# Three small index tables of the expert stage of an audio-tower kernel, padded to 64 bytes per partition

## The chip, the cores and the metric

The kernel runs on one core of a Trainium2 chip. The metric is the device time of one execution in microseconds (us). The number quoted for a kernel is the median of several executions. Five engines work side by side, each on its own queue of instructions: PE (TensorE: matmuls, with the loads of stationary operands shown as a separate row, PEld), DVE (VectorE), ACT (ScalarE), POOL (GpSimd) and SP (SyncE, which here only issues DMAs). They wait for each other on semaphores. Operands lie in on-chip memory, which has 128 partitions; a tensor has the same byte offset in every partition. PE writes its results into a separate memory, PSUM, which this change doesn't touch.

## The reference, cut to what matters

128 sequences of 375 frames become 128 x 23 = 2944 tokens of 512 values. After a tokeniser and one attention layer comes a feed-forward layer with one shared expert and 8 routed ones, of which every token uses two:

```python
scores = softmax(xf @ gate_w)                        # xf: 2944 x 512, after a layer norm
_, sel = top_k(scores + expert_bias, 2)
top_scores = take_along_axis(scores, sel, axis=1)
order = argsort(sel.reshape(-1), stable=True)        # (token, choice) pairs sorted by expert
token_idx = order // 2
routed_in = xf[token_idx] * top_scores.reshape(-1)[order][:, None]
h = silu(ragged_dot(routed_in, w1, counts)) * ragged_dot(routed_in, w3, counts)   # 448 inner values
routed_out = ragged_dot(h, w2, counts)
out = silu(xf @ sw1) * (xf @ sw3) @ sw2              # the shared expert
out = out.at[token_idx].add(routed_out)
```

All values are float32. The kernel computes a product of float32 matrices as three passes: each operand is split into a high part, which is what TensorE's fp32r type keeps, and the low part that is left, and it adds high x high, high x low and low x high.

## The kernel before, in words

Four stages run one after another: the tokeniser, attention, routing together with the shared expert, and the routed experts. The change is in the last, `run_experts`.

The pairs (token, choice) have been sorted into slots in device memory. There are 30 blocks of 256 slots (two halves of 128), each belonging to one expert. The table has two words for each slot: the row of its token and its score. For one block the stage does this:

- SP loads the expert's weights in four parts c of 128 rows (L1751, L1754) into `eraw` and `eraw2`. ACT copies them into the high tensors `ew13_hi` and `ew2_hi` (L1831, L1839, L1840), and DVE subtracts to get `ew13_lo` and `ew2_lo` (L1949, L1950).
- POOL loads the block's part of the table into `entry` (L1771), and gathers the 256 rows into `gathered` by an indirect DMA for each half (L1780). It copies the row numbers into `dest` (L1789), adding the zeros of `none`.
- DVE multiplies the rows by their scores (L1959). PE transposes them into PSUM (L1908), ACT takes the high part into `ext_hi` (L1844), and DVE puts the low part into `ext_lo` (L1964).
- PE forms gate and up values in four groups m (L1898). Groups 0, 1 and 2 have 24 matmuls each, group 3 has 12: 84 in all. The moving operand is a 128 x 256 piece of `ext_hi` or `ext_lo`, the stationary one a 128 x 128 piece of the weights.
- For each m, ACT takes silu of the gate (L1850, into `egated`), DVE multiplies it by the up values (L1969, into `ehidden`), ACT takes the high part (L1856, `ehid_hi`), DVE the low part (L1975, `ehid_lo`).
- PE multiplies by w2 (L1919, L1920, L1924): 22 matmuls with a moving 128 x 512 piece of the weights and a stationary piece of `ehid_hi` or `ehid_lo`. ACT copies the result to `y` (L1862), and POOL adds y's rows to the output by an indirect DMA for each half (L1805).

Every engine runs one written-out order over the blocks. In one step of it, the block called rear is multiplied, the next one (front) has its weights split and its rows transposed, and the one after that (after) is loaded and gathered. PE's order in a step is: gate and up of rear, transposes of front, w2 products of rear. ACT's order for each m is: silu of rear, the casts of part m + 1 of front's weights, the high part of the inner values; then the high part of front's rows; then part 0 of the weights of after; then y. DVE follows the same pattern, and its split of front's rows (L1964) stands behind the inner values of m = 3. PE's gate and up of the next block waits for that split:

```python
if m == 0:
    pe.wait_ge(turned_lo, HALVES * (r + 1))
```

Tensors are laid one behind another in each partition, and each starts at the next multiple of 32 bytes. In this order, the stage has `eraw`, `eraw2`, `ew13_hi`, `ew13_lo`, `ew2_hi`, `ew2_lo`, `entry`, `dest`, `none`, `gathered`, `ext_hi`, `ext_lo`, `egated`, `ehidden`, `ehid_hi`, `ehid_lo`, `y`, `eturnstile`. The sizes of the first six are multiples of 128 bytes, and they all start 64 bytes past a multiple of 128. So does `entry`.

Of the kernel before, what the change touches and what calls it, by code (L numbers as in the profile page):

```python
# [5 lines left out]
ALU = mybir.AluOpType  # L6
# [4 lines left out]
U32 = mybir.dt.uint32  # L11

P = 128
# [1653 lines left out]
def run_experts(nc, w1, w2, w3, ident, rows, table, expert_of, out, h_stored):  # L1667

    with ExitStack() as ctx:
        def sb(name, shape, dt=F32):  # L1670
            return ctx.enter_context(nc.sbuf_tensor(name, shape, dt))

        def sem(name):
            return ctx.enter_context(nc.semaphore(name))

        HALVES = SLOTS // P
# [4 lines left out]
        w13_lo = sb("ew13_lo", [P, 2, KC, 2 * HID], F32R)  # L1681
        w2_hi = sb("ew2_hi", [P, 2, MC, DIM], F32R)
        w2_lo = sb("ew2_lo", [P, 2, MC, DIM], F32R)
        entry = sb("entry", [P, 2, HALVES, 2], U32)
        dest = sb("dest", [P, 2, HALVES], U32)
        none = sb("none", [P, HALVES], U32)
        gathered = sb("gathered", [P, 2, HALVES, DIM])
        xt_hi = sb("ext_hi", [P, 2, KC, SLOTS], F32R)
        xt_lo = sb("ext_lo", [P, 2, KC, SLOTS], F32R)
# [14 lines left out]
        turnstile_set = sem("turnstile_set")  # L1704
# [14 lines left out]
        dest_ready = sem("dest_ready")  # L1719
# [5 lines left out]
        def steps(eng, step):  # L1725


            def three(u, i):
                step(*(earlier(u, i, n, BTURNS, 2) for n in range(3)))
            run_steps(eng, BTURNS, 2, 2, three, peeled=2)  # L1730

        def count(at):
            return at[0] * 2 + at[1]

        def is_first(at, n=1):
            return isinstance(at[0], int) and count(at) < n
# [3 lines left out]
        @block.sync  # L1740
        def _(sp):
            def step(after, front, rear):
                if after:
                    f = count(after)
                    e = sp.value_load(expert_of[0:1, bass.ds(f, 1)], min_val=0, max_val=EXPERTS - 1)  # L1745
                    for c in range(KC):
                        if not is_first(after):

                            sp.wait_ge(w_lo_done, KC * (f - 1) + c + 1)
                        for at, w, cols in PARTS:  # L1750
                            sp.dma_start(raw[:, c, at:at + cols.stop - cols.start],  # L1751
                                         w13[w][bass.ds(e, 1), c * P:c * P + P, cols]
                                         .rearrange("a p n -> (a p) n")).then_inc(w_in[c], 16)
                        sp.dma_start(raw2[0:HCS[c], c, :], w2[bass.ds(e, 1), c * P:c * P + HCS[c], :]  # L1754
                                     .rearrange("a p n -> (a p) n")).then_inc(w_in[c], 16)
            steps(sp, step)

        @block.gpsimd
        def _(pool):
            pool.memset(turnstile[:], 0.0).then_inc(turnstile_set, 1)  # L1760
            pool.memset(none[:], 0).then_inc(turnstile_set, 1)
            pool.wait_ge(turnstile_set, 2)


            def gather(at):
                (u, i), n = at, count(at)
                if not is_first(at, 2):

                    pool.wait_ge(turned, HALVES * (n - 1))
                    pool.wait_ge(dest_ready, n - 1)  # L1770
                pool.dma_start(entry[:, i], table[bass.ds(n * SLOTS, SLOTS), :]  # L1771
                               .rearrange("(h p) w -> p h w", p=P)).then_inc(entry_in, 16)

                pool.wait_ge(entry_in, 16 * (n + 1))
                if not is_first(at):
                    pool.wait_ge(turnstile_set, n + 2)
                pool.tensor_tensor(turnstile[:, 0:1], turnstile[:, 1:2], turnstile[:, 1:2], ALU.mult)\
                    .then_inc(turnstile_set, 1)
                for half in range(HALVES):
                    pool.indirect_dma_start(out=gathered[:, i, half, :], out_offset=None, in_=rows[:, :],  # L1780
                                            in_offset=bass.IndirectOffsetOnAxis(ap=entry[:, i, half, 0:1], axis=0))\
                        .then_inc(gathered_in[i], 16)

            def keep_destinations(at):
                i, n = at[1], count(at)
                if not is_first(at, 2):

                    pool.wait_ge(y_added, 16 * HALVES * (n - 1))
                pool.tensor_tensor(dest[:, i, :], entry[:, i, :, 0], none[:], ALU.add).then_inc(dest_ready, 1)  # L1789

            def add_rows(at):
                i, n = at[1], count(at)
                if is_first(at):
                    pool.wait_ge(h_stored, 16 * TILES)
                else:

                    pool.wait_ge(y_added, 16 * HALVES * n)
                pool.wait_ge(dest_ready, n + 1)
                for half in range(HALVES):
                    pool.wait_ge(y_taken, HALVES * n + half + 1)  # L1800
                    if half or not is_first(at):
                        pool.wait_ge(rows_let_by, HALVES * n + half)
                    pool.tensor_tensor(turnstile[:, 2:3], turnstile[:, 1:2], turnstile[:, 1:2], ALU.mult)\
                        .then_inc(rows_let_by, 1)
                    pool.indirect_dma_start(out=out[:, :],  # L1805
                                            out_offset=bass.IndirectOffsetOnAxis(ap=dest[:, i, half:half + 1], axis=0),
                                            in_=y[:, half, :], in_offset=None, compute_op=ALU.add)\
                        .then_inc(y_added, 16)

            def step(after, front, rear):  # L1810
                if after:
                    gather(after)
                if front:
                    keep_destinations(front)
                if rear:
                    add_rows(rear)
            steps(pool, step)
            pool.wait_ge(y_added, 16 * HALVES * BLOCKS)
# [177 lines left out]
def build(nc, x, W, b, g1, b1, g2, b2, Wq, Wk, Wv, Wo, gate_w, w1, w2, w3, sw1, sw2, sw3, bias, out):  # L1996
    normed_t = nc.dram_tensor("normed_t", (WIN, P, 2, KC, WT), F32).ap()
    rows = nc.dram_tensor("rows", (TOK + SLOTS, DIM), F32).ap()
    table = nc.dram_tensor("table", (BLOCKS * SLOTS, 2), U32).ap()
    with ExitStack() as ctx:  # L2000
        ident = ctx.enter_context(nc.sbuf_tensor("ident", [P, P], F32))
        h_sb = ctx.enter_context(nc.sbuf_tensor("h_sb", [P, WIN * TPW, DIM], F32))
        constants(nc, ident)
        tokenise(nc, x, W, b, g1, b1, g2, b2, ident, h_sb, normed_t)
        attend(nc, Wq, Wk, Wv, Wo, ident, h_sb, normed_t)
        slots = ctx.enter_context(nc.sbuf_tensor("slots", [P, 2, TILES], U32))
        expert_of = ctx.enter_context(nc.sbuf_tensor("expert_of", [1, BLOCKS], U32))
        h_stored = ctx.enter_context(nc.semaphore("h_stored"))
        route_and_share(nc, gate_w, bias, sw1, sw2, sw3, ident, h_sb, normed_t, rows, table, slots, expert_of, out,
                        h_stored)  # L2010
        run_experts(nc, w1, w2, w3, ident, rows, table, expert_of, out, h_stored)
# [31 lines left out]
```

## Time and profile before

| | us |
|---|---|
| median of 3 runs | 1975.93 (1974.96 to 1977.76) |
| the profiled execution, its own time | 1976.42 |
| its span in the trace | 1974.8 |
| PE busy in the span | 1842.7 (93%) |
| DVE busy | 1323.4 (67%) |
| ACT busy | 1032.6 (52%) |
| POOL busy | 578.8 (29%) |
| matmuls of the expert stage, first start to last | 1471.81 to about 1963 |

An engine's busy time is the sum of its instructions. A matmul's duration in the trace includes its run through the array, so that neighbours overlap and the durations add up to more than the time they take; the pace of a row of matmuls is read from the distance between their starts. PEclk is the clock that PE was granted, as a share of 2.4 GHz. A row of the view in order of time gives start, duration, engine, line, operation, out<-in (the moving operand first for PE) and the shape; "x8" is a row of eight. A bracket at its end is the engine's idle time before it and what ended that.

### The profile page before, as it was taken

The numbers are of one execution on the slowest core, as the hardware profiler recorded it, in microseconds if no ns is written. First come the engines' busy times: TensorE is split into PE (matmuls) and PEld (weight loads), VectorE is DVE, ScalarE is ACT, GpSimd is POOL, SyncE is SP. The second block draws the span as 40 slices with busy tenths as digits, with TensorE's granted clock in tenths as the row PEclk, the third lists the DMA queues.
The fourth block names the chain that finished last, engine by engine and source line by source line (L and its number), as shares of the span: only waits on it lengthen the run. The fifth ranks groups of instructions, "written<-read, shape, count | busy, mean of one in ns | idle before, by whom it ended". The sixth has DMA issues, their size and how long they took to land. (4 is left out here: it accounts for less than half of the span.)

```text
span 1974.8 us, 35631 instructions
## 1 busy us (share of the span) xinstructions
PE 1842.7 (93%) x10925; PEld 1618.5 (82%) x10925; DVE 1323.4 (67%) x2679; ACT 1032.6 (52%) x2238; POOL 578.8 (29%) x910
## 2 busy tenths in 40 slices
PE   5999499999999999999999984999959999999997
PEld 4787378888888888888888874988949999999996
DVE  4998367777777767767767763455237777777774
ACT  3554255654655655655555553332136666666664
POOL 2555211111111111111111113110744444444442
PEclk9999699999999999999999986999979999999999
DMA  4343521221221221221221207572758888888883
GB/s 123 124 143 108 172 75 39 74 74 37 74 74 37 74 74 37 74 74 37 74 74 37 74 7 188 158 212 104 139 175 217 232 232 233 231 234 232 233 231 80
DMA packets 145518, 243.17 MB, mean 123 GB/s; under 512 B 43073, under 2 KB 96513, under 8 KB 140353
## 3 DMA queue, kind: packets, MB, share of 16 engines
q1 hardware_dynamic: 125840, 197.86, 32.1%
q0 software_dynamic: 19632, 44.75, 10.4%
q8 instruction: 23, 0.38, 0.1%
q14 instruction: 23, 0.18, 0.0%
HBM read 189.49 MB, written 53.06 MB: 123 GB/s over the span
## 5 line engine op out<-in xcount | busy, mean ns | idle before, releaser
L611 POOL TENSOR_TENSOR rs<-var,aminus_half 128x4 f32<-128x4 f32 (+2 forms) x128 | 154.8, 1210 | 792.9 <-DVE var L913 792.9
L746 PE MATMUL proj_ps<-aw_hi,hn 128*128 (+2 forms) x768 | 247.2, 404 | 20.0 <-DVE aw_lo L896 16.6
L746 PE MATMUL proj_ps<-aw_hi,o_t 128*128 (+3 forms) x768 | 247.6, 403 | 0.0
L1898 PE MATMUL egu_ps<-ext_hi,ew_hi 128*128 128x256 f32 x840 | 240.0, 286 | 5.8 <-DVE ext_lo L1964 4.9
L1898 PE MATMUL egu_ps<-ext_lo,ew_hi 128*128 128x256 f32 x840 | 237.7, 283 | 0.0
L1898 PE MATMUL egu_ps<-ext_hi,ew_lo 128*128 128x256 f32 x840 | 237.7, 283 | 0.0
L746 PE MATMUL kv_ps<-aw_hi,hn 128*92 (+1 forms) x1024 | 190.2, 284 | 4.5 <-DVE aw_lo L896 4.5
L1949 DVE TENSOR_TENSOR ew_lo<-eraw,ew_hi 128x896 fp32r<-128x896 f32 x120 | 131.1, 1092 | 80.3 <-ACT ew_hi L1840 80.3
L1898 PEld LDWEIGHTS egu_ps<-ext_hi,ew_hi 128*128 128x128 f32 x840 | 159.5, 190 | 17.7 <-issue 11.5
L746 PEld LDWEIGHTS proj_ps<-aw_hi,hn 128*128 128x128 f32 (+1 forms) x768 | 133.7, 187 | 43.3 <-issue 21.3
L746 PEld LDWEIGHTS proj_ps<-aw_hi,o_t 128*128 128x128 f32 (+1 forms) x768 | 136.7, 185 | 29.0
L1898 PEld LDWEIGHTS egu_ps<-ext_hi,ew_lo 128*128 128x128 f32 x840 | 158.6, 189 | 0.0
L1898 PEld LDWEIGHTS egu_ps<-ext_lo,ew_hi 128*128 128x128 f32 x840 | 158.6, 189 | 0.0
L746 PEld LDWEIGHTS kv_ps<-aw_hi,hn 128*92 128x92 f32 x1024 | 145.2, 159 | 10.4 <-DVE aw_lo L896 4.9
L746 PE MATMUL proj_ps<-aw_lo,hn 128*128 (+3 forms) x384 | 152.1, 396 | 0.0
L746 PE MATMUL proj_ps<-aw_lo,o_t 128*128 (+2 forms) x384 | 151.9, 396 | 0.0
L746 PE MATMUL kv_ps<-aw_lo,hn 128*92 (+1 forms) x512 | 143.2, 280 | 0.0
L635 ACT ACTIVATE e<-turn_ps,other_seq 92x92 f32<-92x92 f32 x512 | 128.0, 329 | 1.3 <-PE turn_ps L746 1.3
L1448 PE MATMUL gu_ps<-sxt,sw_hi 128*128 128x368 f32 x448 | 118.0, 338 | 9.1 <-DMA sxt<-normed_t 9.1
L1831 ACT CAST ew_hi<-eraw 128x896 fp32r<-128x896 f32 x120 | 112.7, 939 | 23.2 <-DMA eraw<-in_L_ffn_w 23.2
L910 DVE TENSOR_REDUCE ssq<-scratch 128x4 f32<-128x512 f32 (+2 forms) x128 | 87.3, 682 | 54.3 <-ACT scratch L656 52.3
L973 DVE TENSOR_TENSOR h_sb<-h_sb,proj_ps 128x512 f32 (+3 forms) x96 | 65.6, 683 | 74.2 <-PE proj_ps L746 74.2
(234 smaller groups left out, 4622.7 us busy)
## 6 DMA issues: line engine op xcount, KB each, us to landing
hn<-normed_t SPq DMA_DIRECT2D x32, 1472.0 KB, 6.9
eraw<-in_L_ffn_w SPq DMA_DIRECT2D x120, 224.0 KB, 3.5
eraw<-in_L_ffn_w SPq DMA_DIRECT2D x120, 192.0 KB, 3.7
eraw<-in_L_ffn_w SPq DMA_DIRECT2D x90, 256.0 KB
sxt<-normed_t SPq DMA_DIRECT2D x8, 1472.0 KB, 8.3
normed_t<-ht POOLq DMA_DIRECT2D x16, 512.0 KB, 3.9
normed_t<-fht SPq DMA_DIRECT2D x16, 512.0 KB, 4.9
xin<-in_x SPq DMA_DIRECT2D x16, 460.0 KB
```

Of the source, the lines that this page charges most:

```text
L611: pool.tensor_tensor(rs[0:R, s, :], var[0:R, s, :], minus_half[0:R, :], ALU.pow)\
L635: one = act.activation(*queries, ACT.Exp, bias=other_seq[:, j:j + 1], scale=float(HD) ** -0.5)
L746: mm = pe.matmul(out, lhs, rhs, start=start and n == 0, stop=stop and n == len(pairs) - 1)
L910: dve.tensor_reduce(ssq[0:R, s, :], squares[0:R, :].rearrange("p (h d) -> p h d", h=REP), AX.X, ALU.add).then_inc(summed, 1)
L973: dve.tensor_tensor(tile, tile, proj_ps[0:R, (j + 1) % 2, :], ALU.subtract).then_inc(h_added, 1)
L1448: mm = pe.matmul(gu_ps[:, m % 2, k, 0:WT], lhs, rhs, start=c == 0 and q == 0, stop=c == KC - 1 and q == 2)
L1831: act.copy(w13_hi[:, i, c], raw[:, c]).then_inc(w_hi_done, 1)
L1898: mm = pe.matmul(gu_ps[:, m, k, :], lhs, rhs[:, i, c, :], start=c == 0 and q == 0, stop=c == KC - 1 and q == 2)
L1949: dve.tensor_tensor(w13_lo[:, i, c], raw[:, c], w13_hi[:, i, c].bitcast(F32), ALU.subtract)
```

## The change

The three tables get 16 words in each partition, and the code works on views of their first words:

```diff
-        entry = sb("entry", [P, 2, HALVES, 2], U32)
-        dest = sb("dest", [P, 2, HALVES], U32)
-        none = sb("none", [P, HALVES], U32)
+        entry = sb("entry", [P, 16], U32)[:, 0:4 * HALVES].rearrange("p (a h w) -> p a h w", a=2, h=HALVES)
+        dest = sb("dest", [P, 16], U32)[:, 0:2 * HALVES].rearrange("p (a h) -> p a h", a=2)
+        none = sb("none", [P, 16], U32)[:, 0:HALVES]
         gathered = sb("gathered", [P, 2, HALVES, DIM])
...
-            pool.memset(none[:], 0).then_inc(turnstile_set, 1)
+            pool.memset(none, 0).then_inc(turnstile_set, 1)
...
-                pool.tensor_tensor(dest[:, i, :], entry[:, i, :, 0], none[:], ALU.add).then_inc(dest_ready, 1)
+                pool.tensor_tensor(dest[:, i, :], entry[:, i, :, 0], none, ALU.add).then_inc(dest_ready, 1)
```

Before, the tables hold 32, 16 and 8 bytes, and with the rounding to 32 they take 96. Now they take 64 each, 192 together. All that lies behind them moves up by 96 bytes: `gathered`, `ext_hi`, `ext_lo`, `egated`, `ehidden`, `ehid_hi`, `ehid_lo` and `y` start at a multiple of 128 bytes, where they started 32 bytes past one. `eraw` to `ew2_lo` stay where they are, 64 bytes past a multiple of 128. No instruction, DMA or wait is added, removed or put elsewhere in its queue.

## Rows read from the trace of the kernel before

**Rows 1.** Busy time by stretch; columns: us, busy time of each engine, clock, DMA share, GB/s:

```profile
1538.75:1702.52 163.77, 163.41 (x1140) 150.14 (x1141) 117.05 (x200) 110.38 (x211) 79.22 (x90) 1.00 0.86 232
```

**Rows 2.** The chain that ended last, from 1400 us on, shares by engine and line:

```profile
by line: PE egu_ps L1898 54.0%; PE ey_ps L1924 22.0%; PE ext_ps L1908 4.4%; PE ey_ps L1919 2.4%; PE ey_ps L1920 2.4%; DMA eraw<-in_L_ffn_w 1.0%; SPq L1751 0.9%; issue 0.6%; POOL out_dram L1805 0.5%; SPq L1754 0.3%; DVE ext_lo L1964 0.2%; DV
```

**Rows 3.** Order of time, one block's turn: ACT, DVE, and PE at the block's edge:

```profile
1727.78 0.38 ACT L1850 ACTIVATE egated<-egu_ps 128x256 f32<-128x256 f32 x1 [0.84 <-PE egu_ps L1898]
...
1731.91 0.41 DVE L1975 TENSOR_TENSOR ehid_lo<-ehidden,ehid_hi 128x256 fp32r<-128x256 f32 x1
...
1732.25 0.41 DVE L1969 TENSOR_TENSOR ehidden<-egu_ps,egated 64x256 f32<-64x256 f32 x1
...
1732.69 0.41 ACT L1856 CAST ehid_hi<-ehidden 64x256 fp32r<-64x256 f32 x1 [1.71 <-DVE ehidden L1969]
...
1733.12 1.07 ACT L1844 CAST ext_hi<-ext_ps 128x512 fp32r<-128x512 f32 x2
...
1733.74 1.29 DVE L1964 TENSOR_TENSOR ext_lo<-ext_ps,ext_hi 128x512 fp32r<-128x512 f32 x2 [0.19 <-ACT ext_hi L1844]
...
1734.82 0.39 PE L1920 MATMUL ey_ps<-ew_lo,ehid_hi 128*128 128x512 f32 x1
...
1735.27 0.38 PE L1898 MATMUL egu_ps<-ext_hi,ew_hi 128*128 128x256 f32 x1
```

**Rows 4.** Order of time, PE: gate and up from its second matmul (83), start of w2:

```profile
1718.50 0.39 PE L1920 MATMUL ey_ps<-ew_lo,ehid_hi 128*128 128x512 f32 x1
...
1718.84 0.38 PE L1898 MATMUL egu_ps<-ext_hi,ew_hi 128*128 128x256 f32 x1
...
1719.06 0.28 PE L1898 MATMUL egu_ps<-ext_hi,ew_lo 128*128 128x256 f32 x1
...
1729.02 1.03 PE L1908 MATMUL ext_ps<-ident,gathered 128*128 128x128 f32 x8
...
1730.13 0.40 PE L1924 MATMUL ey_ps<-ew_hi,ehid_lo 128*128 128x512 f32 x1
```

**Rows 5.** Order of time, PE in attention: starts of 12 kv_ps, 3 o_ps, the next:

```profile
599.67 0.40 PE L746 MATMUL kv_ps<-aw_hi,hn 128*92 x2
...
601.08 0.33 PE L746 MATMUL o_ps<-p_hi,v 92*128 92x368 f32 x1
...
601.58 0.40 PE L746 MATMUL proj_ps<-aw_hi,o_t 128*128 x1
```

**Rows 6.** Order of time, PE: 23 starts in the tokeniser, 20 in shared w2:

```profile
158.57 0.39 PE L325 MATMUL acc<-w_hi,xt_lo 128*128 128x512 f32 x1
...
163.85 0.26 PE L309 MATMUL xt_ps<-ident,xin 112*128 112x112 f32 x1
...
1373.82 0.39 PE L1468 MATMUL y_ps<-sw_hi,hid_lo 128*128 128x512 f32 x1
...
1378.45 0.39 PE L1464 MATMUL y_ps<-sw_lo,hid_hi 128*112 128x512 f32 x1
```

**Rows 7.** Order of time, PE: shared gate and up, 23 starts and 12 starts:

```profile
1273.29 0.33 PE L1448 MATMUL gu_ps<-sxt,sw_lo 128*128 128x368 f32 x1
...
1277.12 0.60 PE L1420 MATMUL fht_ps<-ident,norm 128*128 128x128 f32 x4
...
1427.50 0.50 PE L1448 MATMUL gu_ps<-sxt,sw_hi 128*128 128x368 f32 x2
...
1429.53 0.50 PE L1448 MATMUL gu_ps<-sxt,sw_hi 128*128 128x368 f32 x2
```

**Rows 8.** DVE's groups by line and shape: busy us, mean ns | idle before:

```profile
L1950 DVE TENSOR_TENSOR ew_lo<-eraw,ew_hi 128x512 fp32r<-128x512 f32 x90 | 61.6, 684 | 0.0
...
L1975 DVE TENSOR_TENSOR ehid_lo<-ehidden,ehid_hi 128x256 fp32r<-128x256 f32 x90 | 37.4, 415 | 1.4 <-ACT ehid_hi L1856 1.4
...
L1522 DVE TENSOR_TENSOR hid_lo<-hidden,hid_hi 128x368 fp32r<-128x368 f32 x24 | 13.0, 540 | 8.2 <-ACT hid_hi L1378 7.9
```

**Rows 9.** DMA queues and issues, 1530 to 1930 us: packets, MB, share; us to landing:

```profile
q0 software_dynamic: 11697, 25.49, 31.9%
...
gathered<-rows,entry POOLq DMA_INDIRECT x50, 4.8
```

**Rows 10.** Order of time, POOL: the last indirect DMA:

```profile
1966.31 1.56 POOL L1805 DMA_INDIRECT out_dram<-y,dest  x1 [0.16 <-issue]
```

## The prediction

> **What bounds the kernel now.** I read the busy time by stretch first. Ten blocks of the expert stage take 163.77 us [rows 1], 16.38 us each; the clock stands at its upper level all through, and PE is busy for 163.41 of them, DVE for 117, ACT for 110. All 30 blocks and their edges make some 500 us of the span, and nothing ahead of them is touched, so only this stage can change. The chain of waits says the same: from 1400 us on PE's two products carry 81% of it, gathers none, and DVE's `ext_lo` only 0.2% [rows 2].
>
> That last figure hides something, and the order of time shows it. At a block's edge the last w2 matmul starts at 1734.82; at w2's pace of 0.2345 us (below) the next could start at 1735.06, but it starts at 1735.27, which is 0.24 us after the second `ext_lo` ends (1733.74 + 1.29 = 1735.03) [rows 3]. At the edge before, it is 1718.50 + 0.2345 = 1718.74 against 1718.84 [rows 4]. So PE waits for DVE in each turn, by 0.21 and 0.10 us in turn, and both paths are long by nearly the same amount. The chain that closes the loop is: 72 gate and up matmuls (m = 0 to 2), then ACT's silu of m = 2 at 1727.78, the casts and splits of ACT and DVE, `ext_hi`, `ext_lo`, and the next block's first matmul at 1735.27, 7.49 us later [rows 3]. PE's other work (12 matmuls, transposes, w2) runs beside these 7.49 us and ends 0.10 to 0.21 us too early to matter.
>
> **The change part by part.** It removes and adds no instruction, DMA or wait. Three things could differ: PE's pace on moved operands, the durations of ACT and DVE on them, and the DMA packets of `gathered` and `y`.
>
> Gate and up. From the second matmul to the transposes 83 take 1729.02 - 1719.06 = 9.96 us, 120.0 ns each [rows 4]; 256 columns at 2.4 GHz would be 106.7. The moving operand sits 32 bytes past a multiple of 128, and will sit on one. The stationary weights stay 64 past. Is the gap of 13 ns due to the start? By allocation kv_ps moves 256 columns that begin at a multiple of 128 and takes (601.08 - 599.67)/12 = 117.5 ns, with 92 stationary columns in place of 128 [rows 5]. With 368 columns, o_ps starts 32 or 96 past and takes (601.58 - 601.08)/3 = 167 ns [rows 5]; the shared expert's gu_ps starts at 0 or 64 past and takes (1277.12 - 1273.29)/23 = 166.5 in one run and (1429.53 - 1427.50)/12 = 169.2 in another [rows 7]. So a start at 32 is no slower there than a start at 0, and every run is some 8 to 13% above its columns at the clock. I take 0. The bounds are kv_ps below, 2.5 ns less for each, and the spread of gu_ps above, 1.6% or 1.95 ns more. 72 matmuls in each of 30 blocks stand on the chain: 2160 x -2.5 ns = -5.4 us to 2160 x 1.95 ns = +4.2 us.
>
> The w2 products. Here the stationary operand moves from 32 past to 0. They take (1734.82 - 1730.13)/20 = 234.5 ns [rows 3, 4]. Twins with stationary operands at 0 or 64 take (163.85 - 158.57)/23 = 229.6 in the tokeniser and (1378.45 - 1373.82)/20 = 231.5 in the shared expert [rows 6]. A gain of 3 to 4.9 ns on 22 matmuls is 0.07 to 0.11 us a block, and all of it goes into PE's wait for `ext_lo`, since what is late next is already the later one. Only the last block has no such wait: 0.1 us at most. A loss has 0.10 to 0.21 us of cover in each block, 4.5 ns a matmul at the tighter edge. I count 0.
>
> ACT and DVE. On the chain after silu stand `ehid_lo` 0.41, `ehidden` 0.41, `ehid_hi` 0.41, two `ext_hi` 1.07 and two `ext_lo` 1.29 [rows 3], 3.6 us that read or write moved tensors. DVE's split of 256 values takes 415 ns with all operands 32 past. The shared expert's 368 values, all on multiples of 128, take 540, and 512 values at 64 past take 684 [rows 8]. The last two give 1.0 ns a value, so 256 would take 540 - 112 x 1.0 = 428 at such starts. The moved ones are thus 13 ns or 3% below that line; an aligned start shows no gain. I take 0. Bounds: 3% of 3.6 us is 0.11 us a block, over 29 edges +3.2 us; below, the gain ends where PE itself is the later one, 0.10 and 0.21 us in turn, 29 x 0.155 = -4.5 us. ACT's parts go with DVE's.
>
> DMA. A packet of POOL's queue takes 0.319 x 400 us x 16 engines / 11697 = 0.175 us, and a gather lands 4.8 us after its issue [rows 9], with no place in the chain [rows 2]. The scatter is in the way only at the end: the last one is issued at 1966.31, 8.5 us before the span ends [rows 10]. Its 128 rows are 8 packets an engine, 1.4 us; a tenth more or less is 0.14 us for each half, so +-0.3 us, and I take 0.
>
> Here the Trainium skill (DMA: Bandwidth & Descriptors, "How a descriptor splits into AXI transactions") speaks against the change: reads go by stretches that begin at multiples of 256 bytes, and a start off such a multiple pays for what is fetched below it. By allocation `y` starts 32 past a multiple of 256 now and 128 past after. By the page, a row of 2048 bytes then costs 68 beats in place of 65. The estimate from that page is 5% of 1.4 us for each half, +0.14 us in all, inside the bound above. No row here shows packets by their start.
>
> The sum is 0 against the profiled execution's 1976.42 us (span 1974.8 and 1.6 around it). That execution stands 0.5 us above the median of 1975.93, the runs spread from 1974.96 to 1977.76, and I forecast the median: 1975.9. No change from it can be told within 0.2%, 3.95 us, that is from 1972.0 to 1979.9.
>
> **The rivals.**
>
> A, PE's start matters: gate and up falls to the pace of kv_ps. For it: the same 256 columns, the only such pair [rows 4, 5]. Against: kv_ps also has fewer stationary columns, and at 368 columns the start makes no difference [rows 5, 7]. It gives 1975.9 - 5.4 = 1970.5.
>
> B, the splits of ACT and DVE get shorter, and PE's wait goes. For it: the wait is there in each turn [rows 3, 4]. Against: rows 8. What is late next is PE's own w2 row, so it ends at 1975.9 - 4.5 = 1971.4.
>
> C, the other side: the beat of the long row of matmuls settles at another pace. It is a place where the same form ran at 166.5 and at 169.2 ns [rows 7]. Moved operands change how the reads of moving and stationary operands fall together. At 1.95 ns more on 2160 matmuls the time is 1975.9 + 4.2 = 1980.1. It decides from 3.95/2160 = 1.83 ns a matmul on; below that it can't be told. Against: all blocks keep one pace, with either buffer.
>
> D, the gap above 106.7 ns is due to the start, and goes whole: the time would fall by 2160 x 13.3 ns = 28.7 us, to 1947.2. Against: operands on multiples of 128 keep a gap of 7% and more [rows 5 to 7]. The Trainium skill (TensorE: Matmul & The Clock Gate, "Back-to-back issue gap") leaves an isolated matmul its columns over 2.4 GHz and 2.5 ns, by which estimate the time would be 1952.6; the traces here don't bear it out in these stages.
>
> That the tensors don't land where the text says is unlikely, since the sizes add up (96 bytes before, 192 after), and it would give the forecast's time.
>
> **How the numbers follow.** The forecast has 0.64. A has 0.15, B 0.06, D 0.03 and C 0.12. A, B and D are faster by over 0.2%, 0.24 together; C is slower, 0.12; the rest is within 0.2%. The likeliest case alone spans 1972.0 to 1979.9. The range reaches to A and C with the runs' spread: 1969.5 to 1980.5; outside it lie D and the far ends of A and C.
>
> **What would show it.** Right: gate and up still at 120 ns from start to start, ten blocks still in about 163.8 us, `ext_lo` still ending 0.24 us before the next block's first matmul at the long edge, DVE's 256-value split still near 415 ns; w2 may go to 230 ns with no effect. A shows as 117 to 118 ns and blocks of some 16.2 us, B as an unchanged pace with edges that close up, C as 122 ns. The prediction is wrong if ten blocks move by more than 1.3 us (a third of 3.95), or if the time moves with the stage unchanged.

## The result, and the profile after

The changed kernel takes 1966.21 us (median of 6 runs, 1964.79 to 1968.35) against 1976.01 us for the kernel before (6 runs, 1974.96 to 1977.76): a ratio of 0.9951, 95% interval 0.9938 to 0.9964. It is 9.8 us faster. The forecast was no change, and the time lies below the low end of its range.

The order of the instructions is the same on every engine. Ten blocks of the expert stage, from the first matmul of one to the first of the tenth after, in the busy time by stretch of the kernel after (the columns of [rows 1]), and below it the chain that ended last from 1400 us on (answering to [rows 2]):

```profile
1536.70:1696.30 159.60, 159.17 (x1143) 145.23 (x1144) 117.21 (x201) 110.70 (x212) 79.28 (x90) 1.00 0.88 239
```

```profile
by line: PE egu_ps L1898 52.8%; PE ey_ps L1924 22.0%; PE ext_ps L1908 5.1%; PE ey_ps L1920 2.4%; PE ey_ps L1919 2.4%; DMA eraw<-in_L_ffn_w 1.2%; SPq L1751 1.0%; issue 0.8%; POOL out_dram L1805 0.6%; SPq L1754 0.2%; DVE ext_lo L1964 0.2%; DV
```

Ten blocks take 159.60 us where they took 163.77: 0.42 us less for each, at the same granted clock. The chain still runs through PE, but gate and up's share (`egu_ps`) fell by 1.2 points. Where the time went is seen in order of time on PE (as in [rows 3, 4]; start, duration). One block, with the w2 matmuls on both sides of it:

```profile
1599.89 0.40 PE L1920 MATMUL ey_ps<-ew_lo,ehid_hi 128*128 128x512 f32 x1
1600.42 0.38 PE L1898 MATMUL egu_ps<-ext_hi,ew_hi 128*128 128x256 f32 x1
1600.64 0.28 PE L1898 MATMUL egu_ps<-ext_hi,ew_lo 128*128 128x256 f32 x1
...
1609.94 0.28 PE L1898 MATMUL egu_ps<-ext_lo,ew_hi 128*128 128x256 f32 x1
1610.17 1.09 PE L1908 MATMUL ext_ps<-ident,gathered 128*128 128x128 f32 x8
...
1611.33 0.39 PE L1924 MATMUL ey_ps<-ew_hi,ehid_lo 128*128 128x512 f32 x1
...
1615.91 0.40 PE L1920 MATMUL ey_ps<-ew_lo,ehid_hi 128*128 128x512 f32 x1
1616.30 0.38 PE L1898 MATMUL egu_ps<-ext_hi,ew_hi 128*128 128x256 f32 x1
```

From the second gate and up matmul to the last are 82 steps: (1609.94 - 1600.64)/82 = 113.4 ns each, where [rows 4] gave 120.0. w2 takes (1615.91 - 1611.33)/20 = 229.0 ns where it took 234.5. Not every block is that fast. Another one of the same execution:

```profile
1744.15 0.28 PE L1898 MATMUL egu_ps<-ext_hi,ew_lo 128*128 128x256 f32 x1
...
1753.81 0.28 PE L1898 MATMUL egu_ps<-ext_lo,ew_hi 128*128 128x256 f32 x1
```

That is 117.8 ns. Each block keeps one pace from end to end; after the first block, which runs partly at a lower granted clock (0.88 from 1470 to 1489 us), 22 of 29 run at 113.4 and 7 at 117.8, where all 29 ran at 120.0 before. With 72 matmuls of a block on the chain, that is 72 x (22 x 6.6 + 7 x 2.2) ns = 11.6 us. The profiled execution, the fastest of the six, has a span of 1963.1 us, 11.7 less than before. The stage itself, from the first matmul of its second block to the last of w2, before and after:

```profile
1489.58 0.38 PE L1898 MATMUL egu_ps<-ext_hi,ew_hi 128*128 128x256 f32 x1
...
1962.94 0.39 PE L1920 MATMUL ey_ps<-ew_lo,ehid_hi 128*128 128x512 f32 x1
```

```profile
1488.60 0.39 PE L1898 MATMUL egu_ps<-ext_hi,ew_hi 128*128 128x256 f32 x1
...
1950.91 0.39 PE L1920 MATMUL ey_ps<-ew_lo,ehid_hi 128*128 128x512 f32 x1
```

It takes 462.3 us where it took 473.4, 11.1 less.

The rest of the loop, as the prediction follows it, ACT and DVE in the same two turns (answering to [rows 3]):

```profile
1592.87 0.39 ACT L1850 ACTIVATE egated<-egu_ps 128x256 f32<-128x256 f32 x1 [0.68 <-PE egu_ps L1898]
...
1598.89 1.29 DVE L1964 TENSOR_TENSOR ext_lo<-ext_ps,ext_hi 128x512 fp32r<-128x512 f32 x2 [0.19 <-ACT ext_hi L1844]
...
1613.06 0.41 DVE L1975 TENSOR_TENSOR ehid_lo<-ehidden,ehid_hi 128x256 fp32r<-128x256 f32 x1
...
1614.26 1.07 ACT L1844 CAST ext_hi<-ext_ps 128x512 fp32r<-128x512 f32 x2
...
1614.88 1.29 DVE L1964 TENSOR_TENSOR ext_lo<-ext_ps,ext_hi 128x512 fp32r<-128x512 f32 x2 [0.20 <-ACT ext_hi L1844]
```

At the long edge `silu` of m = 2 to the next first matmul is 1600.42 - 1592.87 = 7.55 us (7.49 before). The second `ext_lo` ends at 1600.18 and 1616.17, 0.24 and 0.13 us ahead of the next block's first matmul. PE's wait there has grown: from 1599.89 + 0.229 = 1600.12 to 1600.42 are 0.30 us, and from 1615.91 + 0.229 = 1616.14 to 1616.30 are 0.16 (0.21 and 0.10 before). The groups by line and shape show no change on DVE [rows 8], and the DMA issues of 1530 to 1930 us show the gather landing 0.4 us later [rows 9], while the 224 KB loads of weights landed in 3.0 us in place of 3.5; neither shows among PE's waits there:

```profile
L1950 DVE TENSOR_TENSOR ew_lo<-eraw,ew_hi 128x512 fp32r<-128x512 f32 x90 | 61.7, 685 | 0.0
...
L1975 DVE TENSOR_TENSOR ehid_lo<-ehidden,ehid_hi 128x256 fp32r<-128x256 f32 x90 | 37.5, 417 | 1.4 <-ACT ehid_hi L1856 1.4
```

```profile
gathered<-rows,entry POOLq DMA_INDIRECT x50, 5.2
out_dram<-y,dest POOLq DMA_INDIRECT x50, 6.2
```

The scatter landed in 6.2 us before as well. So the whole gain is the pace of gate and up, on instructions whose count, shape and clock are unchanged. What sets that pace is what the experiments ask.

### The profile page after: what moved, and what is told of

Its sections match the earlier page's. It is cut to its first block and busy times, and to the rows that moved or that the text cites. A ratio compares the mean times of both kernels' runs of the same rounds, so it can differ in the third digit from the quotient of the medians.

```text
span 1963.1 us, 35631 instructions
## 1 busy us (share of the span) xinstructions
PE 1829.9 (93%) x10925; PEld 1605.0 (82%) x10925; DVE 1324.3 (67%) x2679; ACT 1031.9 (53%) x2238; POOL 580.1 (30%) x910
```

## Experiments

In each, small unused tiles are put between the expert stage's tiles (`sb` gives addresses in the order of its calls, 4 bytes a word), so only starts differ. All runs were timed against the kernel before on the same chip. The expectations name these theories. M: the start of the streamed (moving) operand decides, here the rows `ext_hi` and `ext_lo`. S: the stationary operand's start, or the tables themselves. W: the w2 half. R: the distance from the stationary operand's start to the streamed one's; R256 is R with this distance taken mod 256 bytes.

All results first. A distance is the start of the streamed operand less that of the stationary one, mod 256: rows less weights for gate and up, weights less inner values for w2. Paces are taken from start to start within each block's run of matmuls, over the 29 blocks after the first, with the number of blocks (for w2 the median block); "gain" is against the kernel before, timed beside it; "sum" is 72 matmuls x the blocks' differences to 120.0 ns.

| run | weights, rows, inner values start at (mod 256) | gate/up distance: ns (blocks) | w2 distance: ns | us | gain, us | sum, us |
|---|---|---|---|---|---|---|
| before | 192, 32, 32 | 96: 120.0 (29) | 160: 234.3 | 1976.0 | | |
| after | 192, 128, 128 | 192: 113.4 (22), 117.8 (7) | 64: 229.2 | 1966.2 | 9.8 | 11.6 |
| rows alone | 192, 128, 160 | 192: 113.4 (26), 117.8 (3) | 32: 233.3 | 1964.5 | 11.4 | 12.8 |
| all but the rows | 192, 160, 0 | 224: 118.3 (28), 120.0 (1) | 192: 233.3 | 1972.7 | 3.1 | 3.4 |
| all at 64 | 192, 64, 64 | 128: 118.7 (26), 120.0 (3) | 128: 232.8 | 1971.9 | 3.9 | 2.5 |
| weights too, at 32 | 32, 160, 160 | 128: 118.7 (28), 120.0 (1) | 128: 232.6 | 1973.1 | 2.8 | 2.7 |
| both 64 on | 0, 192, 192 | 192: 113.4 (22), 117.8 (7) | 64: 229.2 | 1964.0 | 12.7 | 11.6 |
| all at 0 | 0, 0, 0 | 0: 119.9 (29) | 0: 229.1 | 1975.8 | 0.9 | 0.1 |
| next 128 | 192, 0, 0 | 64: 117.8 (26), 113.3 (3) | 192: 233.4 | 1970.9 | 5.8 | 5.6 |
| next at 224 | 192, 224, 224 | 32: 116.7 (19), 117.8 (10) | 224: 232.9 | 1970.4 | 5.3 | 6.1 |
| next at 96 | 192, 96, 96 | 160: 118.7 (20), 117.3 (9) | 96: 233.3 | 1972.1 | 3.6 | 3.6 |
| weights alone | 96, 32, 32 | 192: 113.4 (15), 117.8 (14) | 64: 229.3 | 1965.7 | 10.7 | 9.4 |

The sum follows the gain within 2 us in every row. The stage's own length, read in each trace as above, follows it more closely: it is shorter than before by 11.1 us in the run after, then in the order of the table by 12.5, 3.3, 2.4, 2.4, 11.3, 0.3, 5.3, 5.8, 3.6 and 9.1, always within 0.6 us of the sum. With all 84 matmuls of a block on the chain the sum for the run after would be 13.5. The intervals of the ratios are about 0.1% (2 us) to either side in the runs near 0.998 and some 0.16% in those near 0.994.

One limit holds for the whole table. All tiles between weights and rows, and between rows and inner values, are multiples of 512 bytes but for the tables and pads. So the rows' distance is, up to such a multiple, the bytes of tables and pads ahead of the rows: 96 before, 192 after, 192 in the rows alone and the weights alone, 320 in the run called next 128, 416 in next at 96. Runs that agree mod 256 here agree mod 512 too, and what is said of 256 bytes below could hold of 512 as well.

**Which tensor: the rows alone, and all but the rows.**

```diff
+        sb("pad_a", [P, 24])
         xt_hi = sb("ext_hi", [P, 2, KC, SLOTS], F32R)
         xt_lo = sb("ext_lo", [P, 2, KC, SLOTS], F32R)
+        sb("pad_b", [P, 8])
         gated = sb("egated", [P, 2, SLOTS])
```

Expected of the rows alone (the tables as before):

> Of the change, only ext_hi and ext_lo move to a multiple of 128 bytes (96 bytes of padding ahead of them, 32 behind); the rest stays 32 bytes past one. Theory M (the start of PE's moving operand sets the pace of gate and up, and 72 of its 84 matmuls stand on the closed chain): gate and up at 113 to 118 ns a matmul as in the changed kernel, w2 still at 234 ns, ten blocks in 159 to 161 us, total about 1966 (ratio 0.995). Theory S (the stationary ehid operands or the tables and row buffers carry the gain): 120 ns, 1976, ratio 1.000. Theory W (half of it is the w2 products): 1970 to 1971.

Measured: 1964.46 us, 0.9941 (0.9925 to 0.9958). A block of it:

```profile
1618.40 0.28 PE L1900 MATMUL egu_ps<-ext_hi,ew_lo 128*128 128x256 f32 x1
...
1627.69 0.28 PE L1900 MATMUL egu_ps<-ext_lo,ew_hi 128*128 128x256 f32 x1
```

9.29/82 = 113.3 ns. The other half has the change's padded tables, and pads of 8 and 24 words at the same two places, which leave the rows 32 bytes past a multiple of 128:

> All of the change but ext_hi and ext_lo, which stay 32 bytes past a multiple of 128. Theory M: gate and up at 120 ns, w2 at 229 to 233 ns with its stationary operand moved, the gain of w2 goes into PE's wait for ext_lo at the block's edge, total 1975.5 to 1976 (ratio 1.000). Theory S: 113 to 118 ns and 1966. Theory W: 1971.

Measured: 1972.71 us, 0.9985 (0.9976 to 0.9995), gate and up at (1627.34 - 1617.63)/82 = 118.4 ns:

```profile
1617.63 0.28 PE L1900 MATMUL egu_ps<-ext_hi,ew_lo 128*128 128x256 f32 x1
...
1627.34 0.28 PE L1900 MATMUL egu_ps<-ext_lo,ew_hi 128*128 128x256 f32 x1
```

What follows: the gain sits in the two row tiles; the w2 half, the tables, `gathered` and `y` bring none that can be told: the second run's 3.1 us are its gate and up (3.4 by the sum). But the second run is no copy of before: its rows are again 32 bytes past a multiple of 128, at 160 in place of 32 mod 256, and its gate and up is 1.7 ns faster. That speaks against M as put here.

**How much alignment: all at 64, and the weights at 32.** The first pads 8 words ahead of `gathered`, the second 24 ahead of the raw weights and 8 ahead of `gathered`, both with the tables as before.

> 32 bytes of padding behind the tables: everything from gathered on starts 64 bytes past a multiple of 128, as the weights do. If a multiple of 64 is enough: 113 to 118 ns, 1966. If it has to be a multiple of 128: 118 to 120 ns, 1974 to 1976. If it is the distance between moving and stationary starts that counts, a multiple of 64 again is enough, with 1966.

> Padding ahead of the weights and behind the tables: weights and all moved tensors alike start 32 bytes past a multiple of 128. Theory M (the moving operand's own start counts): gate and up stays at 120 ns or more, w2, whose moving weights now start 32 past too, at 234 ns or more, total 1976 to 1982. Theory R (the distance between moving and stationary starts counts, and it is now a multiple of 128): 113 to 118 ns, 1966.

Measured: 1971.93 (0.9983, 0.9973 to 0.9992) and 1973.07 us (0.9987, 0.9978 to 0.9997). The rows start at 64 and at 160, weights at 192 and at 32; both have gate and up at 118.7 and w2 at 232.8 and 232.6. So a distance of 0 mod 128 is not the good one, as R first had it. M with 128 bytes needed, and an R whose good distance is another, both still fit.

**M against R: both moved by 64, and all at 0.**

```diff
+        sb("pad_a", [P, 16])
         raw = sb("eraw", [P, KC, 2 * HID])
...
+        sb("pad_b", [P, 16])
         gathered = sb("gathered", [P, 2, HALVES, DIM])
```

Both stand on the changed kernel; the first run has `pad_a` alone.

> The kernel after, with 64 more bytes in front of the experts' first raw weights: the weights (gate/up and w2) start at 0 mod 256 in place of 192, and everything from gathered on at 192 in place of 128; the distance from a gate/up weight's start to its rows' start stays as in the kernel after, both start 64 bytes later. Theory M (the rows, which stream as the moving operand, must start at a multiple of 128): rows now at 64 mod 128, as in the run with everything at 64, so gate/up 118 to 119 ns a matmul and 1972 us. Rival R (the distance between the starts of the two operands decides; 64 mod 128 is the good one): 113.4 ns in most blocks, 1964 to 1966 us, and w2 at 229 ns as in the kernel after.

> As the last, with another 64 bytes in front of gathered: weights and rows all start at multiples of 256. Theory M: rows at a multiple of 128, so 113.4 ns and 1964 to 1966 us. Rival R (distance 64 mod 128 is the good one): the distance is now 0, which gave 118.7 ns in the runs with everything at 64 and with everything at 32, so 118 to 119 ns and 1972 us.

Measured: 1964.02 (0.9934, 0.9918 to 0.9951) and 1975.80 us (0.9996, 0.9986 to 1.0005). PE in order of time, a block of the first:

```profile
1601.60 0.28 PE L1899 MATMUL egu_ps<-ext_hi,ew_lo 128*128 128x256 f32 x1
...
1610.90 0.28 PE L1899 MATMUL egu_ps<-ext_lo,ew_hi 128*128 128x256 f32 x1
```

and one of the second, with the first matmul's wait:

```profile
1602.92 0.38 PE L1900 MATMUL egu_ps<-ext_hi,ew_hi 128*128 128x256 f32 x1 [0.17 <-DVE ext_lo L1966]
1603.14 0.28 PE L1900 MATMUL egu_ps<-ext_hi,ew_lo 128*128 128x256 f32 x1
...
1612.97 0.28 PE L1900 MATMUL egu_ps<-ext_lo,ew_hi 128*128 128x256 f32 x1
```

9.30/82 = 113.4 ns with rows at 64 past a multiple of 128, and 9.83/82 = 119.9 with everything at a multiple of 256. M falls from both sides; and the run below with rows at 0 and weights at 192 has 117.8, so the rows' start alone doesn't set the pace. The second run settles a point of the prediction besides: w2 has its fast pace there (229.1 ns), gate and up its slow one, and the time does not move by what can be told. PE waits for `ext_lo` instead, as the first row says.

**Mod 128 or mod 256, and the other distances.** Pads of 32, 24 and 56 words ahead of `gathered`, on the changed kernel.

> The kernel after with 128 more bytes in front of gathered: rows at 0 mod 256 in place of 128, weights still at 192. Theory M (a multiple of 128 is enough) and rival R taken mod 128: 113.4 ns, 1964 to 1966 us. R taken mod 256 (a distance of 192 is good, one of 64 not), or M if the good starts are the odd multiples of 128: 118 ns, 1972 us. For w2, whose stationary inner values move from 128 to 0 mod 256: 233.3 ns, as in the run with all but the rows, if 256 bytes count there; 229 if only 128 do.

> The kernel after with 96 more bytes in front of gathered: rows and inner values start at 224 mod 256, the weights at 192. Theory R256 (the pace is set by the start of the streamed operand minus that of the stationary one, mod 256, whatever either start is by itself): the rows' distance is 32, w2's is 224; neither has been run, so gate/up lies between the 113.4 and 120.0 ns of the distances run so far, 1964 to 1976 us, and every steady block has one pace or two, none slower than 120.3. Rival A32 (an operand that starts at no multiple of 64 always costs): both operands' starts being off, 118 to 120 ns, 1971 to 1976 us. A pace near 113 would speak against A32, one above 121 against R256's bounds.

> As the last, with 224 bytes in place of 96: rows and inner values at 96 mod 256, weights at 192, so the rows' distance is 160 and w2's 96, the last two that are missing of the eight multiples of 32. Theory R256: between 113.4 and 120.0 ns, 1964 to 1976 us; if the pace went with the distance mod 128 it would equal that of the last run's 32. Rival A32: 118 to 120 ns, 1971 to 1976 us.

Measured: 1970.90 (0.9972, 0.9961 to 0.9983), 1970.42 (0.9972, 0.9961 to 0.9982) and 1972.11 us (0.9982, 0.9972 to 0.9991). With rows 128 bytes on, still at a multiple of 128, a block takes

```profile
1602.29 0.28 PE L1899 MATMUL egu_ps<-ext_hi,ew_lo 128*128 128x256 f32 x1
...
1611.95 0.28 PE L1899 MATMUL egu_ps<-ext_lo,ew_hi 128*128 128x256 f32 x1
```

117.8 ns, and w2 went to 233.4: the pace doesn't repeat every 128 bytes. Whether it repeats every 256 this run doesn't show. The last two runs lie within the paces of the others; one of them (116.7) is faster than the aligned run at 0, so starts off any multiple of 64 need not cost, as A32 had it.

**The proof the other way round: weights alone.** The change undone, 40 words ahead of the raw weights and 24 ahead of `gathered`:

> The change undone, and the experts' weights moved in its place: rows, inner values and all that the change moved start at 32 mod 256, as in the kernel before; the weights start at 96 in place of 192. Rows and inner values thus sit as far from a multiple of 128 as in the kernel before, and the weights now too; but the rows' distance from the weights is 192, and w2's from the inner values 64, as in the kernel after. Theory R256: gate/up at 113.4 ns in most blocks and 117.8 in the others, w2 at 229 ns, 1963 to 1967 us. Rival, the description's reading (what the change moved must start at a multiple of 128): 120 ns and 234 ns, 1976 us.

Measured: 1965.69 us, 0.9943 (0.9927 to 0.9960). A block:

```profile
1602.30 0.28 PE L1900 MATMUL egu_ps<-ext_hi,ew_lo 128*128 128x256 f32 x1
...
1611.61 0.28 PE L1900 MATMUL egu_ps<-ext_lo,ew_hi 128*128 128x256 f32 x1
```

113.5 ns. The whole gain is there without one operand at a multiple of 64. R holds at this distance from a third pair of starts, and the alignment that the change describes is not what it gained by.

**Carrying it to the attention stage.** First a control on top of the run with the rows alone: 24 words ahead of `q_t`.

> The run with the rows alone at a multiple of 128, and besides 96 bytes in front of the attention stage's turned queries: queries, keys and probabilities, which start at 32 and 160 mod 256, start at 128 and 0; inner strides of 1472 bytes keep half of the slices at 64 mod 128. Theory M says that the streamed probabilities (o_ps, 384 matmuls, 166 to 167 ns) and queries (384) gain up to 3 ns where they now start at a multiple of 128, at most 2 us in all: 1962.5 to 1964.5 us. Rival R: the distance from keys to queries and from values to probabilities is unchanged, so those keep their pace; only the second projection changes (stationary attention outputs move by 96 bytes, 1152 matmuls at 231 to 233 ns), by up to 3 ns either way: 1961 to 1967 us.

Measured: 1963.89 us, 0.9940 (0.9923 to 0.9956), the same as without. R was only partly borne out: queries by keys went from 167.8 to 168.6 ns, probabilities by values from 167.6 to 166.8, the denominators from 167.7 to 169.4, though the distance between their operands was kept; and keys and values moved from 117.6 to 117.2 without being touched. These runs are short and their stationary slices change place with each chunk; what sets their pace is open. Then the strides:

```diff
-        hn = sb("hn", [P, 2, 2, KC, WT], F32R)
+        hn = sb("hn", [P, 2, 2, KC, WT + 16], F32R)[:, :, :, :, 0:WT]
...
-        o_t = sb("o_t", [P, 2, REP, WT], F32R)
+        o_t = sb("o_t", [P, 2, REP, WT + 16], F32R)[:, :, :, 0:WT]
```

> The run with 96 bytes in front of the attention stage's queries, and besides both stationary operands of the attention's two projections (rows and attention outputs) laid out with an inner stride of 1536 bytes in place of 1472, so that each slice of them starts at the same place mod 256 as the 512 wide streamed weights: distance 0 for all 2304 matmuls of the two projections, where it was 0, 64, 128 and 192 in turn. Theory R256, carried over: w2's matmuls run at 229.1 ns at distance 0, the projections now at 231.4 and 232.5: 1152 x 2.3 + 1152 x 3.4 = 6.6 us less than that run, 1957 to 1958 us. Rival: the pace of w2's matmuls is a thing of the expert loop, or the attention stage is held by another engine or the copies that write these tiles: 1962 to 1966 us.

Measured: 1959.14 us, 0.9915 (0.9898 to 0.9931), faster than the changed kernel, whose interval ends at 0.9938. The second projection's twelve matmuls of one tile (a row marked x2 holds two), without the strides:

```profile
600.08 0.63 PE L747 MATMUL proj_ps<-aw_hi,o_t 128*128 x2
...
602.64 0.40 PE L747 MATMUL proj_ps<-aw_lo,o_t 128*128 x1
```

and with them:

```profile
601.55 0.62 PE L747 MATMUL proj_ps<-aw_hi,o_t 128*128 x2
...
604.06 0.40 PE L747 MATMUL proj_ps<-aw_lo,o_t 128*128 x1
```

11 steps: 2.56/11 = 232.7 ns, then 2.51/11 = 228.2. By the line's instructions (first and last start), without and with:

```profile
L747 PE MATMUL proj_ps<-aw_hi,hn x768: 387/394/767, 224.7 to 1157.2; 128*128 x120, 128*112 x60, 128*128 128x512 f32 x8, 128*112 128x512 f32 x4
L747 PE MATMUL proj_ps<-aw_hi,o_t x768: 387/397/629, 276.4 to 1195.8; 128*128 x120, 128*112 x60, 128*128 128x512 f32 x8, 128*112 128x512 f32 x4
```

```profile
L747 PE MATMUL proj_ps<-aw_hi,hn x768: 387/393/763, 227.2 to 1156.0; 128*128 x120, 128*112 x60, 128*128 128x512 f32 x8, 128*112 128x512 f32 x4
L747 PE MATMUL proj_ps<-aw_hi,o_t x768: 387/389/628, 279.4 to 1193.2; 128*128 x120, 128*112 x60, 128*128 128x512 f32 x8, 128*112 128x512 f32 x4
```

The stage runs from 227.2 to 1193.2 in place of 224.7 to 1195.8: 966.0 us, 5.1 less (6.6 expected). Over all their matmuls at the upper clock, first projections fell from 230.9 to 229.8 ns and second ones from 232.5 to 227.2 on tiles of 128 tokens; on the tiles of 112 tokens the second ones went from 232.1 to 233.0, which R does not explain. That the first projection starts 2.5 us later was not followed up. The two profiled executions differ by only 2.3 us in their spans: beside the later start, the one with strides has 7 expert blocks at 117.8 ns and the other 2, and its expert stage is 1.5 us longer.

These projections also give the one hint on the period. With the strides the first one's distance is 0 mod 512 and the second's 256. On tiles of 128 tokens both settle at the same step: the last four steps of a row of twelve in the first average 226.6 to 226.8 ns, all but the first step in the second 226.6 to 226.7. w2's last ten steps in the run with all at 0, whose distance is 256 mod 512 as well, average 227. That fits a period of 256 at this one distance and width.

## Why the prediction was wrong, point by point

- **What bounds the kernel: right.** The loop closes through 72 gate and up matmuls and 7.49 us behind them (now 7.55 at the long edge). Every row of the table fits 72 matmuls a block, within 0.6 us of the stage's length.
- **Gate and up, "I take 0": wrong, and this is the step that failed.** The term was 2160 x 0 with a bound of 2.5 ns below; it measured 6.6 ns in 22 blocks and 2.2 in 7, 11.6 us. The mistake was to take a start as a property of one operand. The twins were sorted by the streamed operand's start alone, and kv_ps, whose stationary slices begin at other places with each chunk and group of tokens, was made the lower bound. Sorted by distance, the expert loop's own paces range from 113.4 to 120.0 ns; of the rows of before, only the tokeniser's `acc` held one distance as steadily as gate and up and w2 do. It was a hint that the prediction passed over: by allocation its streamed weights start at 128 and each of its stationary slices at 64 mod 256, a distance of 64, and it ran at 229.6 ns [rows 6], the pace that w2 took up (229.2) when its own distance went from 160 to 64. Rival A had the direction, for a reason that fell (M), with 2.5 of the 6.6 ns; C looked at the two operands together, as R does, with the wrong sign, and that it is their reads that meet was not tested.
- **w2 at no effect: right.** It went to 229.2 ns, the wait for `ext_lo` grew by 0.06 to 0.09 us a block, and the run with all at 0 shows that pace alone to bring nothing that can be told; the rows alone bring the gain without it.
- **ACT and DVE at 0: right.** 417 against 415 ns for 256 values [rows 8], and B's closing edges did not appear. One reading behind it was loose: the shared expert's 368 values were taken to stand all on multiples of 128, but with 1472 bytes a group the middle one stands 64 past.
- **DMA at 0: right as far as seen.** The scatter landed in 6.2 us both times. The Trainium skill (DMA: Bandwidth & Descriptors, "How a descriptor splits into AXI transactions") was weighed for `y`; the run with the weights alone, which leaves `y` at 32, took 1965.69 us against the change's 1966.21, so nothing of a start's price for the scatter can be told here.
- **D, the whole gap: it did not go.** At 113.4 ns 6.7 ns stay above 256 columns at 2.4 GHz. The Trainium skill (TensorE: Matmul & The Clock Gate, "Back-to-back issue gap") gives 2.5 ns for an isolated matmul, and says that in a stream of weight loads and matmuls both set the spacing. The second part agrees with these runs in so far as moving either operand alone, rows or weights, changed the spacing; the first was reached by no distance.
- **Range and chances.** The low end, 1969.5, came from kv_ps's 2.5 ns, and so did most of the chance of faster, A's 0.15 of 0.24. Gate and up stood 13.3 ns above its columns, and the rows of before bounded that from one side only; a gap that no row explains should have been a wider bound below.

## What to carry to other kernels

Where matmuls with a weight load each run at PE's pace and some 10% above their columns at the clock, look at where streamed and stationary operand begin relative to each other, and try pads in steps of 32 bytes; eight steps cover 256 bytes, and finer ones were not run. Aligning both to 256 gave nothing here for 256 columns. Fix the inner strides first, so that all slices have one distance. And before counting on the gain, ask which run of matmuls closes the loop: the same few nanoseconds were worth 10 us in gate and up and nothing in w2.

## What the runs showed of the hardware

- In the expert stage the pace of back-to-back matmuls goes with the distance between their operands' starts in on-chip memory, not with either start alone: at the upper clock (granted clock 1.00), with distances mod 256, from 113.4 to 120.0 ns with 256 columns (192 best; 0 and 96 worst) and from 229.1 to 234.3 with 512 (0 and 64 best, 160 worst). Two distances at each width were run from several pairs of starts (192 from three and 128 from two for gate and up; 64 from three and 128 from two for w2), and their paces agreed within 0.3 ns. The tokeniser's `acc`, at 64 from other starts and in another stage, had 229.6 [rows 6]. A period of 128 bytes is ruled out; 256 and 512 are not told apart. In the attention stage R is not the whole account: there paces moved by up to 1.7 ns with the distance kept. The good distances are not the same for both widths. Why, for instance a clash between the reads of the streamed operand and the next weight load, was not tested.
- At one distance two paces can occur (113.4 and 117.8 at 192 and at 64), one for each block, in shares that differ between runs of the same distance: 26 of 29 fast, 22 and 15. What picks it at a block's start is open; at 113.4 in all blocks the changed kernel would gain, by estimate, another 72 x 7 x 4.4 ns = 2.2 us.
- The Trainium skill (SBUF — State Buffer, "Operand start alignment") asks of an operand's start that it be a multiple of its element size. All runs here keep to it, with starts at multiples of 32 bytes, and the start alone did not decide the pace: rows at 0 mod 256 ran at 119.9 and at 117.8 ns, rows at 32 at 120.0 and at 113.4.
